# Attention loop written out, and two scores per PSUM pair with one maximum on VectorE

### What is the reference?

```python
# x, ctx: (32, 128, 512) f32; 8 heads of 16 rows each, 512 x 512 scores per head
def _L0_xattn_ref(q, k, v):
    b, d, m = q.shape          # 32, 128, 512
    c = v.shape[1]
    h = N_HEAD                 # 8
    qh = q.reshape(b * h, d // h, m)
    kh = k.reshape(b * h, d // h, -1)
    vh = v.reshape(b * h, c // h, -1)
    scale = 1.0 / jnp.sqrt(jnp.asarray(d // h, dtype=q.dtype))
    qk = jnp.einsum('bdm,bdn->bmn', qh, kh) * scale
    sm = jax.nn.softmax(qk, axis=-1)
    ret = jnp.einsum('bmn,bcn->bcm', sm, vh)
    return ret.reshape(b, c, m)

x = x + _L0_xattn_ref(_layernorm(x, axis=-1), ctx_2048, ctx_2048)
x = x + _L0_ffn_ref(_layernorm(x, axis=-1), L0_ffn_w_router, L0_ffn_w_fc, L0_ffn_w_proj)
# ffn: two experts, each token goes through the one with the larger router score;
# 512 -> 2048, leaky (0.5) and squared, 2048 -> 512, times the router's probability
```

### Which lines change?

`iterations` emits all 36 iterations one after the other, so that every wait's value is a constant; the counting semaphore steps (`settled`) that stood ahead of some instructions go. VectorE's four banks become two pairs of two adjacent banks: the two scores of a pair are signalled once, one `reduce_max` over 2 x 512 elements writes both maxima, and an extra job for VectorE takes a whole pair in the rotation, of which it uses one half.

```diff
-        v_bank = [psum(f"v_bank{n}", [P, 512]) for n in range(4)]
+        v_bank = [psum(f"v_bank{n}", [P, 2, 512]) for n in range(2)]
...
-        def iterations(eng, emit):
-
-            first = RING + 2
-            end = first + (NB - 4 - first) // RING * RING
-            for it in range(-3, first):
+        def iterations(emit):
+
+            for it in range(-3, NB + 1):
                 emit(it, it % RING)
-            with eng.Fori(first, end, RING) as n:
-                for k in range(RING):
-                    emit(n + k, (first + k) % RING)
-            for it in range(end, NB + 1):
-                emit(it, it % RING)
...
-        V_ORDER = [(s, j) for s in range(NQ) for j in range(NCH + (s in (0, 2, 4, 6)))]
+        V_ORDER = [(s, j) for s in range(NQ) for j in (0, 1, MORE)[:2 + (s in (0, 2, 4, 6))]]
...
-                bank, before = v_slot(it, s, j)
-                wait(pe, v_read, before)
-                nc.tensor.matmul(bank[:, :], qst[top:top + HALF, slot, hp, c * P:(c + 1) * P],
-                                 kst[top:top + HALF, slot, hp, :], start=True, stop=True).then_inc(v_filled, 1)
+                pair, before = v_slot(it, s, j // 2)
+                if j % 2 == 0:
+                    wait(pe, v_read, before)
+                last = nc.tensor.matmul(pair[:, a, :], qst[top:top + HALF, slot, hp, c * P:(c + 1) * P],
+                                        kst[top:top + HALF, slot, hp, :], start=True, stop=True)
+                if j % 2 == 1:
+                    last.then_inc(v_filled, 1)
...
-                bank, before = v_slot(it, s, MORE)
+                pair, before = v_slot(it, s, MORE)
+                bank = pair[:, 0, :]
                 wait(pe, v_read, before)
...
-                nc.vector.reduce_max(maxes[:, score_slot(r, s), n:n + 1], v_slot(it, s, j)[0][:, :],
+                nc.vector.reduce_max(maxes[:, score_slot(r, s), u:H * NCH:GH * NCH], v_slot(it, s, j)[0][:, :, :],
                                      AX.X).then_inc(v_read, 1)
```

More of the change, by code:

```diff
@@ L169, in build_program @@
         y_token = sb2("y_token", [P, 1], I32)
-        h_bank, xt_bank = v_bank[0:2], v_bank[2]
+        h_bank, xt_bank = [v_bank[0][:, 0, :], v_bank[0][:, 1, :]], v_bank[1][:, 0, :]
         at_bank, y_bank = a_bank[0:2], o_bank
@@ L227, in has @@
             return not isinstance(b, int) or 0 <= b < NB
-        def iterations(eng, emit):
-            first = RING + 2
-            end = first + (NB - 4 - first) // RING * RING
-            for it in range(-3, first):
-                emit(it, it % RING)
-            with eng.Fori(first, end, RING) as n:
-                for k in range(RING):
-                    emit(n + k, (first + k) % RING)
-            for it in range(end, NB + 1):
+        def iterations(emit):
+            for it in range(-3, NB + 1):
                 emit(it, it % RING)
         def score_unit(it, s, j):
-            u = 2 * s + j // 2
+            u = 2 * s + j
             return (it + 1, u + H) if u < H else (it + 2, u - H)
@@ L316, in load_x @@
                 wait(sp, q_done, b)
-                settled(sp)
                 sp.dma_start(x_in[:, :], x_eh[b]).then_inc(x_loaded, 16)
@@ L408, in store_weights @@
                     sp.dma_start(wst[w][:, :], block_of(it + 1)).then_inc(wst_loaded[w], 16)
-            iterations(sp, step)
+            iterations(step)
             def load_down(p, e):
@@ L503, in power @@
                 pool.wait_ge(have, b + 1)
-                settled(pool)
                 pool.tensor_scalar(tmp[:, :], var, EPS, None, ALU.add).then_inc(mid, 1)
@@ L590, in step @@
                         in_=row[:, last, :], in_offset=None).then_inc(scattered, 16)
-            iterations(pool, step)
+            iterations(step)
             pool.wait_ge(pad_done, 1)
@@ L687, in o_evac @@
                 nc.scalar.activation(o_sb[:, g, :], o_bank[:, :], ACT.Copy).then_inc(o_moved[g], 1)
-            iterations(sc, step)
+            iterations(step)
             nc.scalar.activation(left_mark[:, :], neghalf[:, :], ACT.Copy).then_inc(scalar_left, 1)
@@ L749, in score @@
             def score(it, r, s, j):
-                b, u = score_unit(it, s, j)
+                b, u = score_unit(it, s, j // 2)
                 slot, hp, c = score_slot(r, s), u // NCH, u % NCH
-                top = (1 - j % 2) * HALF
+                a = 1 - j % 2
+                top = a * HALF
                 if u == 0 and j % 2 == 0:
@@ L825, in more_for_vector @@
                 if s == 4:
-                    pe.wait_ge(v_read, v_through(it, 3, NCH - 1))
+                    pe.wait_ge(v_read, v_through(it, 3, 1))
                     nc.tensor.transpose(bank[0:H * NCH, 0:P], maxes[:, (r + 1) % RING, :],
@@ L840, in step @@
                             shift(it, r, s, j)
-                        if v_exists(it, s, j):
+                        if v_exists(it, s, j // 2):
                             score(it, r, s, j)
@@ L844, in step @@
                     more_for_vector(it, r, s)
-            iterations(pe, step)
+            iterations(step)
             pe.wait_ge(scalar_left, 1)
@@ L965, in norm @@
                 dve.wait_ge(v_filled, v_through(it, s, MORE))
-                got = v_slot(it, s, MORE)[0][:, :].rearrange("p (j h r) -> p j h r", j=NCH, h=GH)
+                got = v_slot(it, s, MORE)[0][:, 0, :].rearrange("p (j h r) -> p j h r", j=NCH, h=GH)
                 nc.vector.reciprocal(rsum[:, :, :], got[:, :, :, DH]).then_inc(rsum_done[g], 1)
@@ L975, in maximum @@
                 _, u = score_unit(it, s, j)
-                n = (1 - j % 2) * GH * NCH + u
                 dve.wait_ge(v_filled, v_through(it, s, j))
-                nc.vector.reduce_max(maxes[:, score_slot(r, s), n:n + 1], v_slot(it, s, j)[0][:, :],
+                nc.vector.reduce_max(maxes[:, score_slot(r, s), u:H * NCH:GH * NCH], v_slot(it, s, j)[0][:, :, :],
                                      AX.X).then_inc(v_read, 1)
@@ L989, in input_moments @@
                     wait(dve, bias1_done, b)
-                    settled(dve)
                     nc.vector.bn_aggr(mv1[:, :], stats1[:, :]).then_inc(mv1_done, 1)
@@ L998, in residual @@
                     dve.wait_ge(scattered, 16 * (b - RING + 1))
-                nc.vector.tensor_tensor(row[:, r, 0:M], v_slot(it, 2, MORE)[0][:, :], x_res[:, :],
+                nc.vector.tensor_tensor(row[:, r, 0:M], v_slot(it, 2, MORE)[0][:, 0, :], x_res[:, :],
                                         ALU.add).then_inc(v_read, 1)
@@ L1028, in step @@
                 for s in range(NQ):
-                    for j in range(NCH):
+                    for j in range(2):
                         if (s, j) == (0, 1):
                             input_stats(b)
-                        if (s, j) == (0, 2):
+                        if (s, j) == (1, 0):
                             input_moments(b)
                         if has(last):
+                            if (s, j) == (3, 0):
+                                row_stats(it, last, lr)
                             if (s, j) == (3, 1):
-                                row_stats(it, last, lr)
-                            if (s, j) == (3, 2):
                                 row_moments(last, lr)
-                            if (s, j) == (3, 3):
                                 difference(last, lr)
@@ L1058, in shifts @@
                 wait(dve, c_stacked, 32 * b)
-                top = v_slot(it, 4, MORE)[0][0:H * NCH, 0:P]
+                top = v_slot(it, 4, MORE)[0][0:H * NCH, 0, 0:P]
                 nc.vector.tensor_scalar(cparts[:, HI, :], top, -1.0, None, ALU.mult).then_inc(c_hi_done, 1)
@@ L1064, in shifts @@
                                                op1=ALU.subtract).then_inc(v_read, 1)
-            iterations(dve, step)
+            iterations(step)
             dve.wait_ge(pad_a, 1)
```

### What does the profiler show before the change?

One profiled execution on the slowest core, in us unless ns is written; L12 is line 12 of the kernel. 1 busy time (PEld: TensorE's weight loads), 2 busy tenths in 40 slices (PEclk: granted clock), 3 DMA queues, 4 the chain that ended last, 5 costly groups with the idle time before them and its releaser, 6 DMA issues.

```text
span 1808.9 us, 35067 instructions
## 1 busy us (share of the span) xinstructions
PE 1645.1 (91%) x8920; PEld 1011.4 (56%) x8921; DVE 1110.8 (61%) x2276; ACT 990.8 (55%) x1906; POOL 406.9 (22%) x751
## 2 busy tenths in 40 slices
PE   4999989898989898999848999999998999999997
PEld 2333334333333333433316888888887888888885
DVE  6899978797979797999613343434443444334332
ACT  1788868686878686888743333333333333333332
POOL 3254434343434343443320000000000000000000
PEclk9999999898989999999978999999999999999999
DMA  3454553444535354455447111111116412212121
GB/s 135 137 174 146 173 167 124 160 146 144 180 121 171 116 185 126 161 187 181 148 160 302 48 45 37 47 35 47 38 44 239 164 53 70 66 50 70 52 70 35
DMA packets 153236, 214.83 MB, mean 119 GB/s; under 512 B 10496, under 2 KB 80128, under 8 KB 150592
## 3 DMA queue, kind: packets, MB, share of 16 engines
q1 hardware_dynamic: 147872, 196.78, 34.0%
q0 software_dynamic: 5280, 17.11, 2.4%
HBM read 102.11 MB, written 59.57 MB: 89 GB/s over the span
## 4 chain that ended last, share of the span: by engine, by line
PE 83%; ACT 6%; issue 6%; DVE 3%; DMA 1%; POOL 0%; SPq 0%; ACTq 0%; DVEq 0%; POOLq 0%
PE v_bank L879 21%; PE o_bank L928 20%; PE o_bank L786 13%; PE a_bank L772 13%; PE a_bank L746 6%; PE v_bank L759 4%; PE v_bank L746 3%; DVE maxes L978 2%; ACT probs L620 2%; ACT o_sb L687 2%; PE v_bank L823 1%; ACT qparts L663 1%; DMA x_res<-in_x 1%; PE v_bank L828 0%; DVE stats L984 0%
## 5 line engine op out<-in xcount | busy, mean ns | idle before, releaser
L978 DVE TENSOR_REDUCE maxes<-v_bank 128x1 f32<-128x512 f32 x1024 | 648.9, 680 | 92.5 <-PE v_bank L759 65.9
L620 ACT ACTIVATE probs<-a_bank 128x512 f32<-128x512 f32 x1024 | 550.6, 607 | 177.4 <-PE a_bank L772 174.4
L759 PE MATMUL v_bank<-kst,qst 64*128 64x512 f32 x1024 | 419.1, 486 | 37.9 <-DVE maxes L978 19.4
L928 PE MATMUL o_bank<-down_sb,act_t 128*128 x1584 | 412.0, 402 | 2.1 <-issue 2.1
L772 PE MATMUL a_bank<-qst,kst 64*128 64x512 f32 x1024 | 404.5, 467 | 9.6 <-ACT probs L620 9.4
L879 PE MATMUL v_bank<-up_sb,f_lnt 128*128 x1584 | 402.1, 403 | 4.0 <-issue 2.1
L772 PEld LDWEIGHTS a_bank<-qst,kst 64*128 64x128 f32 x1024 | 171.9, 188 | 313.6 <-ACT probs L620 228.7
L879 PEld LDWEIGHTS v_bank<-up_sb,f_lnt 128*128 128x128 f32 x1584 | 294.2, 190 | 74.7 <-issue 9.2
L786 PE MATMUL o_bank<-probs,vt 128*32 128x512 f32 x2048 | 280.1, 619 | 47.6 <-ACT o_sb L687 46.9
L928 PEld LDWEIGHTS o_bank<-down_sb,act_t 128*128 128x128 f32 x1584 | 288.1, 188 | 62.8 <-issue 3.0
L1111 DVE TENSOR_TENSOR leaky<-v_bank,half_h 128x512 f32<-128x512 f32 x132 | 91.4, 692 | 253.4 <-ACT half_h L720 253.4
(11 more groups left out here) (94 smaller groups left out, 1220.8 us busy)
## 6 DMA issues: line engine op xcount, KB each, us to landing
kst<-kparts SPq DMA_DIRECT2D x96, 256.0 KB, 4.2
qst<-qparts SPq DMA_DIRECT2D x96, 256.0 KB
rows_in<-sorted_rows SPq DMA_DIRECT2D x66, 258.0 KB, 2.8
up_t<-w_parts SPq DMA_DIRECT2D x32, 512.0 KB, 3.5
down_t<-w_parts SPq DMA_DIRECT2D x32, 512.0 KB
down_sb<-down_t SPq DMA_DIRECT2D x8, 2048.0 KB, 12.9
partial<-y_out SPq DMA_DIRECT2D x33, 256.0 KB, 2.9
part_in<-partial SPq DMA_DIRECT2D x33, 256.0 KB, 3.3
```

The lines of the kernel that those rows point to most:

```text
L620: nc.scalar.activation(probs[:, q % 4, j, :], a_slot(it, s, j)[0][:, :], ACT.Exp, scale=SCALE).then_inc(a_read, 1)
L759: nc.tensor.matmul(bank[:, :], qst[top:top + HALF, slot, hp, c * P:(c + 1) * P], kst[top:top + HALF, slot, hp, :], start=True, stop=True). ...
L928: last = nc.tensor.matmul(y_bank[:, :], act_t[:, a, k, :], down_sb[:, place, w, k, :], start=(k == 0 and (a, w) == PRODUCTS[0]), stop=(k = ...
L978: nc.vector.reduce_max(maxes[:, score_slot(r, s), n:n + 1], v_slot(it, s, j)[0][:, :], AX.X).then_inc(v_read, 1)
```

### How long did it take before?

| | |
|---|---|
| median of 3 runs | 1810.39 us |
| profiled execution, time / span | 1810.63 / 1808.9 us |
| busy in the span: PE, DVE, ACT, POOL | 91%, 61%, 55%, 22% |
| granted TensorE clock, mean | 0.972 |
| attention, 100 to 200 us (straight code): PE, DVE, ACT busy | 92.44, 93.72, 85.29 us of 100 |
| attention, 400 to 500 us (loop): PE, DVE, ACT busy | 89.06, 85.17, 77.42 us of 100 |
| granted clock in the same two stretches | 1.00, 0.95 |
| reduce_max on VectorE (L978) | 1024 of them, 648.9 us busy |

### Did it help?

Change in run time: +2.5%.

The changed kernel took 1856.93 us (1852.72 to 1857.41, 4 runs), the kernel before 1811.03 us in the same comparison: a ratio of 1.0249, with a 95% interval of 1.0228 to 1.0271. It is 46 us slower; 1820 us were forecast.

The account below looks back on a forecast made before the run. VectorE was taken to set the pace before, a TensorE-VectorE cycle in even steps with pairs. 1810 - 60 (straight code) + 70 (longer iterations) = 1820 us, 8 times in 10 between 1778 and 1860.

Parts of the forecast that it names:

- Straight code gives back 60 us: Attention stage: writing out the loop removes all its cost over 31 intervals of the once-per-iteration transpose, -60 us.
- The loop's cost is that VectorE stalls at the start of a trip and TensorE waits for it: Attention loop before the change: VectorE sits 3.98 us at a trip's start without visible cause, TensorE then waits.
- A large maximum takes 1.15 to 1.2 us, about 1 us less work per iteration: VectorE, attention stage: one reduction of 1024 elements takes 1.15 to 1.2 us, saving about 1 us per iteration.
- The even steps close a cycle of 3.85 us: first pair, product, second pair, its maximum, and first pair again: TensorE and VectorE, even steps: 0.73 + 1.00 + 0.73 + 1.2 + about 0.2 for handing over, 3.85 us.
- The odd steps take 3.0 us, and the waits for ScalarE's move of the products add 0.3 us net per iteration: TensorE, odd steps: 0.73 + 1.00 + 0.73 plus about 0.6 extra transpose, 3.0 us; two product waits add 0.3 net.
- An iteration takes 27.7 us, 70 us more in 31 intervals: Attention stage: four even and four odd steps, 27.4 us, plus 0.3; against 25.45 us, 70 us more over 31 intervals.

### Why was the prediction right in its direction and wrong in its size?

The main cause of the outcome: two pairs in rotation in place of four single banks cost 103 us (1753.6 us with single banks and straight code, 1856.9 us with pairs and straight code). Of these, 22 us are the one maximum over a whole pair; 81 us are the rotation itself, for with a maximum per score and the same two pairs the kernel still took 1834.8 us. Against the 103 stand 57 us that the loop cost the kernel before, some 50 of them by VectorE's stalls at the loop's jumps back. The pairs end these stalls by themselves, as VectorE's stream is shorter with them; so straight code, the other half of the change, adds nothing.

- *Straight code gives back 60 us.* With single banks it gave 57 us. As a part of the sum it held. What was not seen is who earns it: pairs in the loop took 1856.5 us, the same as pairs in straight code, and filling VectorE's stream with empty instructions up to its old length (308 ahead of the loop, 268 in its body) made that 1913.9 us, 57 us more. The full account is therefore 1811 + 103 - 57 = 1857 us, and the 57 come only once, whether by straight code or by pairs. That the prediction counted them once was luck: it gave them to the straight code alone.
- *The loop's cost is that VectorE stalls at the start of a trip and TensorE waits for it.* Right for most of it: with VectorE's stream alone written out and all other engines still looping, the kernel before fell to 1758.9 us. The last 5 to 7 us came only with straight code on the other engines too.
- *A large maximum takes 1.15 to 1.2 us, about 1 us less work per iteration.* It took 1.23 us on its own and 1.18 each in a row. VectorE's busy time on maxima fell from 648.9 to 620.1 us, 0.9 us per iteration. It bought nothing, as VectorE then waited 158.5 us for TensorE, 93 us more than before.
- *The even steps close a cycle of 3.85 us: first pair, product, second pair, its maximum, and first pair again.* Right: they measured 3.74 us each in all four even steps (the handing over took under 0.1 us and not 0.2), and putting the extra job ahead of the second pair, which opens the cycle, made the kernel 42 us faster with the same work.
- *The odd steps take 3.0 us, and the waits for ScalarE's move of the products add 0.3 us net per iteration.* This is the term that failed. The odd steps came to 13.68 us together (3.09, 4.25, 3.09 and 3.25), not to 12.0 + 0.3. The product of step 4 waited 1.08 us for the move and that of step 0 0.57 us. With single banks in straight code the same product waits the same 1.08 us, but VectorE sets the pace there and the iteration stays at 25.47 us; with pairs the wait is added to TensorE's path. Having ScalarE do the first of the two moves ahead of two other jobs made the kernel 27 us faster, 0.81 us per iteration.
- *An iteration takes 27.7 us, 70 us more in 31 intervals.* It took 28.65 us in steady state; the intervals came to 892.2 us against 792.5 us in the single banks' straight code, 100 us more. The forecast said that the moves may well cost more than was taken, and left them at 0.3 us all the same. The iteration was 0.95 us longer than forecast: the odd steps 1.38 us longer, the even ones 0.43 shorter. In 31 intervals that is 29 of the 37 us between 1820 and 1857. Another 4 us are longer intervals at the stage's ends, and 4 lie outside the intervals or in the measured time of the kernel before (1811 and not 1810 us).

What still parts the pairs from the single banks was only opened in part. The extra job's move was expected to give 85 us, on the thought that an even step would then be as short as an odd one; 42 came. The even steps fell from 14.97 to 13.07 us an iteration and not to 12.2, the odd ones rose from 13.68 to 14.01, and TensorE's granted clock fell five times for some 4 us. With ScalarE's move brought forward as well the kernel took 1803.7 us; VectorE then sets the pace around step 4, and the 50 us that still part it from single banks were not traced to one wait.

### What carries over to other kernels?

Before merging buffers to save instructions on one engine, count how far the filler may run ahead: a buffer freed only as a whole, plus a small job that takes a whole one in an in-order stream, closes a cycle whose length can be added up from the rows. With such a cycle the waits for a third engine, hidden before, are added too, here 0.81 us an iteration of a wait of 1.08, so price those as well. And when two halves of a change can both end the same stall, measure each alone: their gains may be one and the same.

### What did the runs show of the hardware?

VectorE stood still for about 7 us at each jump back of a hardware loop whose body had 268 instructions on it, in two gaps (3.98 and 3.07 us at one jump; 5.24 and 2.48 us at one jump of the filled-up pairs), and not at all with a body of 172. The iteration around such a jump was 8 to 10 us longer than the others. The instruction queue moved 54 packets in both long cases and 22 in the short one, 0.26 MB more over six jumps. TensorE's granted clock from 150 to 750 us was 0.95 in the kernel before, 0.96 with the filled-up pairs, 1.00 with straight code or with pairs in the loop, and 0.99 with the extra job moved ahead, which has no such gaps. After the gaps of the kernel before, in which TensorE had waited up to 3.1 us for VectorE, a product took 1.93 us instead of 1.07. The Trainium skill's page "Runtime: NRT & Kernel Launch", section "Instruction fetch mechanics", says that most engines hold 512 instructions, as two blocks of 256, and that a taken branch to a block that is not held must wait until it is fetched. The stalls at the jump back and the packets that come with them fit this for VectorE. No run here shows where the blocks begin, so whether it is the body's length or its place in the stream that decides is open. ScalarE's body in the same loop has 308 instructions in the built program, with 322 ahead of it, and with pairs the loop cost nothing that the time shows (1856.5 against 1856.9 us). Why its jump back is free is open.

One maximum over 1024 elements in two banks took 1.23 us by itself and 1.18 each in a row of two:

```profile
432.00 2.36 DVE L960 TENSOR_REDUCE maxes<-v_bank 128x2 f32<-128x1024 f32 x2 [0.43 <-PE v_bank L739]
```

A maximum of 512 took 0.69 us by itself and 0.61 each in a row of six. Two of these in a row cost as much as one large one by itself: merging them saved VectorE next to nothing in a full stream, and 0.15 us where each would have run alone.
